# A two-layer block: routed rows taken and given back by a slot table inside the loop, and every second pair of middle scan states added by DMA

### What does this kernel compute?

```python
def step(h, inputs):                          # L0_attn, per token
    dt_t, B_t, C_t, x_t = inputs
    h = jnp.exp(dt_t[..., None] * A) * h + (dt_t * x_t)[..., None] * B_t[:, None, :]
    y = jnp.einsum('bdn,bn->bd', h, C_t)      # sum over 16 states
    return (h, y)
...
w, idx = jax.lax.top_k(logits, K)             # L0_ffn: K = 2 of E = 8
w = jax.nn.softmax(w, axis=-1)
gates = jnp.einsum('bske,bsk->bse', jax.nn.one_hot(idx, E, dtype=x.dtype), w)
h = xhat[:, :, None, :] * ln_g + ln_b
a = jax.nn.gelu(jnp.einsum('bseh,ehf->bsef', h, W1) + b1, approximate=False)
y = jnp.einsum('bsef,efh->bseh', a, W2) + b2
y = y + x[:, :, None, :]
out = jnp.einsum('bseh,bse->bsh', y, gates)
x = _layernorm(x + out)
```

### What was edited?

In the scan, a pair of a middle state (1 to 14) is added by DMA when the sum of state and pair number is odd: one pair of each such state, 56 in all instead of 32. There is a fourth buffer for the diagonals of B. In the routed part the rows are no longer scattered and the slots no longer cleared. A slot table (which token stands in each slot, with which gate) is made from one-hot tables and 32 matmuls. The loop gathers the rows of each tile from the normalised rows in DRAM, weighs the answer, and adds it by an indirect DMA to rows in DRAM that already hold X times its own factor. W2 (8 MB) is loaded in an earlier stage. Behind the loop X is read back.

```diff
-            DECAYS, STATES, READS, DIAGS = 3, 4, 3, 3
+            DECAYS, STATES, READS, DIAGS = 3, 4, 3, 4
...
-            SENT = (1, 5, 9, 13)
+            def is_sent(p):
+                n = state_of(p)
+                return 0 < n < NS - 1 and (n + p) % 2 == 1
...
-             (slots.rearrange("(p j) d -> p j d", p=P), zero[:].unsqueeze(1).broadcast_to([P, NT, D]), slots_zeroed)]
+             (W2[:].rearrange("p (e b) f -> p e b f", e=E), w["W2"], W2_loaded)]
...
# SyncE, stage ahead of the loop
-                    sp.dma_start(W2[:].rearrange("p (e b) f -> p e b f", e=E), w["W2"]).then_inc(W2_loaded, 16)
+                    for g in range(GROUPS):
+                        sp.wait_ge(hat_ready, (g + 1) * GT)
+                        sp.dma_start(hat_dram[g * GS:(g + 1) * GS, :].rearrange("(t p) d -> p t d", p=P),
+                                     hat[:, g * GT:(g + 1) * GT, :]).then_inc(stored, 16)
+                    for g in range(GROUPS):
+                        sp.wait_ge(owned, (g + 1) * GT)
+                        sp.dma_start(rows_out[g * GS:(g + 1) * GS, :].rearrange("(t p) d -> p t d", p=P),
+                                     X[:, g * GT:(g + 1) * GT, :]).then_inc(stored, 16)
+                    sp.dma_start(rows_out[S:S + P, :], X[:, 0, :]).then_inc(stored, 16)
+                    sp.wait_ge(expert_ready, 1)
+                    for h in range(2):
+                        load_W1(sp, h, h)
+                        load_b2(sp, h, h)
+                    sp.wait_ge(stored, (2 * GROUPS + 1) * 16)
# TensorE
+                    for c in range(2 * TILES):
+                        if c % TILES == 0:
+                            pe.wait_ge(info_ready, c // TILES + 1)
+                        last = nc.tensor.matmul(found_ps[:].rearrange("p v n -> p (v n)"), hot_place[:, c, :],
+                                                info[:, c, :, :].rearrange("p v n -> p (v n)"), start=(c == 0), stop=(c == 2 * TILES - 1))
+                    last.then_inc(found_ready, 1)
# ScalarE
+                    for t in range(TILES):
+                        nc.scalar.activation(X[:, t, :], X[:, t, :], ACT.Identity, scale=own[:, t:t + 1]).then_inc(owned, 1)
# VectorE: the slot table (TILES 16, NT 39, NV 5)
+                    for n in range(2):
+                        c = slice(n * TILES, (n + 1) * TILES)
+                        CN, CP, CVN = [P, TILES, NT], [P, TILES, P], [P, TILES, NV, NT]
+                        link(V.tensor_tensor(hot_tile[:, c, :], before_it[:, c].unsqueeze(2).broadcast_to(CN),
+                                             tile_base[:].unsqueeze(1).broadcast_to(CN), ALU.is_equal))
+                        link(V.tensor_tensor(hot_place[:, c, :], within[:, c].unsqueeze(2).broadcast_to(CP),
+                                             places[:].unsqueeze(1).broadcast_to(CP), ALU.is_equal))
+                        V.tensor_tensor(info[:, c, :, :], hot_tile[:, c, :].unsqueeze(2).broadcast_to(CVN),
+                                        values[:, c, :].unsqueeze(3).broadcast_to(CVN), ALU.mult).then_inc(info_ready, 1)
...
# GpSimd, the loop
-                            nc.gpsimd.indirect_dma_start(slots, bass.IndirectOffsetOnAxis(ap=position[:, n, t:t + 1], axis=0),
-                                                         hat[:, t, :], None).then_inc(scattered, 16)
+                    def gather(k):
+                        if k >= 2:
+                            pool.wait_ge(turned_ready, k - 1)
+                        nc.gpsimd.indirect_dma_start(rows[k % 2][:], None, hat_dram,
+                                                     bass.IndirectOffsetOnAxis(ap=take[:, k:k + 1], axis=0)).then_inc(rows_loaded[k % 2], 16)
+                    def give_back(k):
+                        pool.wait_ge(answer_kept, k + 2)
+                        if k:
+                            pool.wait_ge(stored[(k - 1) % 2], (k - 1) // 2 * 16 + 16)
+                        nc.gpsimd.indirect_dma_start(rows_out, bass.IndirectOffsetOnAxis(ap=give[:, k:k + 1], axis=0), answer[k % 2][:], None,
+                                                     compute_op=ALU.add).then_inc(stored[k % 2], 16)
+                    for k in range(4):
+                        gather(k)
+                    for k in range(NT):
+                        if k + 4 < NT:
+                            gather(k + 4)
+                        give_back(k)
# SyncE, the loop
-                        sp.dma_start(answers[bass.ds(k * P, P), :], answer[h][:]).then_inc(stored[h], 16)
+                    for k in range(2, NT):
+                        sp.wait_ge(product_ready, (k - 1) * 2)
+                        load_W1(sp, k, k % 2)
...
+                    for g in range(GROUPS):
+                        sp.dma_start(X[:, g * GT:(g + 1) * GT, :], rows_out[g * GS:(g + 1) * GS, :].rearrange("(t p) d -> p t d", p=P)).then_inc(rows_back[g], 16)
# VectorE, the loop
-                        nc.vector.tensor_tensor(answer[h][:], answer_ps[:, 0:D], b2[h][:], ALU.add).then_inc(answer_kept, 1)
+                        nc.vector.tensor_tensor(plain[:], answer_ps[:, 0:D], b2[h][:], ALU.add).then_inc(plain_ready, 1)
+                        dve.wait_ge(plain_ready, k + 1)
+                        if k >= 2:
+                            dve.wait_ge(stored[h], k // 2 * 16)
+                        nc.vector.tensor_scalar(answer[h][:], plain[:], share[:, k:k + 1], None, ALU.mult).then_inc(answer_kept, 1)
# behind the loop: the 32 gathers of answers and the weighing on VectorE go
-                            nc.gpsimd.indirect_dma_start(got[:, 2 * t + n, :], None, answers,
-                                                         bass.IndirectOffsetOnAxis(ap=position[:, n, t:t + 1], axis=0)).then_inc(fetched[t // GT], 16)
```

More of the change, by code:

```diff
@@ L422, in state_of @@
                 return p * PAIR % PER // IB
-            summed_by = list(itertools.accumulate(state_of(p) not in SENT for p in range(PAIRS_)))
-            sent_by = [sum(state_of(q) in SENT for q in range(p % STEP, p + 1, STEP)) for p in range(PAIRS_)]
+            def is_sent(p):
+                n = state_of(p)
+                return 0 < n < NS - 1 and (n + p) % 2 == 1
+            summed_by = list(itertools.accumulate(not is_sent(p) for p in range(PAIRS_)))
+            sent_by = [sum(is_sent(q) for q in range(p % STEP, p + 1, STEP)) for p in range(PAIRS_)]
             def of_unit(u):
@@ L478, in add_up @@
                     def add_up(p):
-                        if state_of(p) in SENT:
+                        if is_sent(p):
                             return
@@ L859, in route_ahead @@
     router_loaded = keep.enter_context(nc.semaphore("route_router_loaded"))
[L860 to L866, removed]
+    W2_loaded = keep.enter_context(nc.semaphore("route_W2_loaded"))
     ahead = [(rw[:], w["router_W"], router_loaded), (rb[:], w["router_b"], router_loaded),
-             (slots.rearrange("(p j) d -> p j d", p=P), zero[:].unsqueeze(1).broadcast_to([P, NT, D]), slots_zeroed)]
-    return (rw, rb, slots, router_loaded, slots_zeroed), ahead
+             (W2[:].rearrange("p (e b) f -> p e b f", e=E), w["W2"], W2_loaded)]
+    return (rw, rb, W2, router_loaded, W2_loaded), ahead
 HEADS = 16
@@ L914, in route_to_two @@
     NT = route_tiles(w)
-    rw, rb, slots, router_loaded, slots_zeroed = kept
+    rw, rb, W2, router_loaded, W2_loaded = kept
     BIG = 3.0e38
     hat = xT[:].rearrange("p b s -> p (b s)").rearrange("p (t d) -> p t d", d=D)
-    answers = nc.dram_tensor("route_answers", [NT * P, D], F32).ap()
+    hat_dram = nc.dram_tensor("route_hat", [S, D], F32).ap()
+    rows_out = nc.dram_tensor("route_rows_out", [S + P, D], F32).ap()
     with ExitStack() as outer:
@@ L922, in keep @@
             return outer.enter_context(nc.sbuf_tensor(f"route_{n}", shape, dt))
-        W2 = keep("W2", [P, E * FB, D])
-        gates = keep("gates", [P, 2, TILES])
-        position = keep("position", [P, 2, TILES], U32)
+        take = keep("take", [P, NT], U32)
+        give = keep("give", [P, NT], U32)
+        share = keep("share", [P, NT])
+        W1 = [keep(f"W1_{h}", [P, DB, FF]) for h in range(2)]
+        b2 = [keep(f"b2_{h}", [P, D]) for h in range(2)]
         expert = keep("expert", [P, NT], I32)
@@ L930, in route_to_two, with expert_of, load_W1, load_b2 @@
         b1 = keep("b1", [P, E, FB])
-        W2_loaded = outer.enter_context(nc.semaphore("route_W2_loaded"))
+        W1_loaded = [outer.enter_context(nc.semaphore(f"route_W1_loaded{h}")) for h in range(2)]
+        b2_loaded = [outer.enter_context(nc.semaphore(f"route_b2_loaded{h}")) for h in range(2)]
+        rows_back = [outer.enter_context(nc.semaphore(f"route_rows_back{g}")) for g in range(GROUPS)]
+        def expert_of(eng, k):
+            return eng.value_load(expert[0:1, bass.ds(k, 1)], min_val=0, max_val=E - 1)
+        def load_W1(sp, k, h):
+            e = expert_of(sp, k)
```

(125 more changed lines are left out.)

33 lines of the change are left out of this document (5 added, 28 removed).

### Where does the old version spend its time?

One profiled execution on the slowest core, in us unless ns is written; L12 is line 12 of the kernel. 1 busy time (PEld: TensorE's weight loads), 2 busy tenths in 40 slices (PEclk: granted clock), 3 DMA queues, 4 the chain that ended last, 5 costly groups with the idle time before them and its releaser, 6 DMA issues. The chain is left out here.

```text
span 2106.4 us, 31802 instructions
## 1 busy us (share of the span) xinstructions
PE 1741.0 (83%) x10347; PEld 1196.1 (57%) x10348; DVE 1162.5 (55%) x2139; ACT 893.4 (42%) x1640; POOL 492.7 (23%) x351
## 2 busy tenths in 40 slices
PE   5989999999869996099999747699997999932794
PEld 3357777777658994099999534133332333421573
DVE  5457787877644445000000255788886888768413
ACT  2376777776123334043443222056564656420011
POOL 0018888888301110500000323000000000000141
PEclk9789999999989998599999878699998999965697
DMA  2004343333130003355566462500202020020354
GB/s 74 3 16 91 81 94 82 85 81 85 31 134 1 0 0 161 133 177 199 194 197 207 143 155 76 169 26 2 55 3 56 2 56 2 1 80 0 108 167 125
DMA packets 88095, 176.47 MB, mean 84 GB/s; under 512 B 12978, under 2 KB 54412, under 8 KB 82332
## 3 DMA queue, kind: packets, MB, share of 16 engines
q1 hardware_dynamic: 73132, 145.61, 21.7%
q0 software_dynamic: 14848, 29.37, 6.9%
HBM read 122.16 MB, written 36.01 MB: 75 GB/s over the span
## 5 line engine op out<-in xcount | busy, mean ns | idle before, releaser
L1890 DVE TENSOR_REDUCE heads_partial<-heads_round 128x1 f32<-128x401 f32 (+11 forms) x715 | 369.9, 575 | 89.3 <-PE heads_round L1792 51.4
L587 POOL TENSOR_TENSOR mamba_read<-mamba_state,mamba_c_all 128x1024 f32<-128x1024 f32 x128 | 312.5, 2460 | 197.2 <-DVE mamba_state L567 153.6
L1874 ACT ACTIVATE heads_probs<-heads_scores 128x1024 f32<-128x1024 f32 (+4 forms) x296 | 260.3, 918 | 214.9 <-PE heads_scores L1824 107.5
L567 DVE TENSOR_TENSOR_SCAN mamba_state<-mamba_decay,mamba_a_log,mamba_ring 128x512 f32<-128x512 f32 x192 | 232.4, 1264 | 63.5 <-ACT mamba_decay L530 51.6
L1792 PE MATMUL heads_round<-heads_k,heads_q 96*128 96x401 bf16 (+11 forms) x715 | 227.2, 360 | 29.4 <-DVEq L1905 16.2
L530 ACT ACTIVATE mamba_decay<-mamba_dt,mamba_rate 128x512 f32<-128x512 f32 x256 | 184.5, 721 | 63.4 <-DVE mamba_state L567 58.9
L474 PEld LDWEIGHTS mamba_ring<-mamba_diag_b,mamba_x 128*128 128x128 f32 x1536 | 182.4, 192 | 33.9 <-issue 30.9
L1264 DVE TENSOR_TENSOR route_answer<-route_answer_ps,route_b 128x256 f32<-128x256 f32 x39 | 16.6, 424 | 322.0 <-PE route_answer_ps L1213 322.0
L474 PE MATMUL mamba_ring<-mamba_diag_b,mamba_x 128*128 128x128 f32 x1536 | 183.7, 275 | 2.2 <-DVE mamba_state L567 1.5
L1792 PEld LDWEIGHTS heads_round<-heads_k,heads_q 96*128 96x128 bf16 x715 | 63.5, 98 | 214.5 <-DVE heads_partial L1890 148.7
L486 PE MATMUL mamba_y_ps<-mamba_read,ident 128*128 128x512 f32 x384 | 180.5, 593 | 2.3 <-POOL mamba_read L587 2.3
(11 more groups left out here) (416 smaller groups left out, 2691.3 us busy)
## 6 DMA issues: line engine op xcount, KB each, us to landing
route_W<-in_L_ffn_W_dram SPq DMA_DIRECT2D x39, 1024.0 KB, 4.9
mamba_c_all<-mamba_spread SPq DMA_DIRECT2D x64, 256.0 KB, 3.4
mamba_inner<-mamba_read POOLq DMA_DIRECT2D x32, 512.0 KB, 5.6
heads_q<-heads_q SPq DMA_DIRECT2D x20, 384.0 KB, 5.9
heads_k<-heads_k SPq DMA_DIRECT2D x20, 300.2 KB, 8.5
route_slots<-route_zero SPq DMA_DIRECT2D x1, 4992.0 KB, 16.5
route_b<-in_L_ffn_b_dram SPq DMA_DIRECT2D x39, 128.0 KB, 2.9
route_rows<-route_slots SPq DMA_DIRECT2D x39, 128.0 KB, 4.6
```

Of the source, the lines that this page charges most:

```text
L567: nc.vector.tensor_tensor_scan(state[p % STATES][:, u % PAIR, :], decay[u % DECAYS][:], ring[:, slot_of_unit[u] % RING, :], carry[:, n, m: ...
L587: nc.gpsimd.tensor_tensor(read[p % READS][:], state[p % STATES][:], c_all[k % 2][:].unsqueeze(1).broadcast_to([P, PAIR, C]), ALU.mult).the ...
L1874: nc.scalar.activation(probs[u % 2][0:m, 2 * p:2 * p + 2, c:512], scores[p][0:m, :, c:512], ACT.Exp, scale=SCALE).then_inc(probs_ready, 1)
L1890: V.reduce_max(partial[:, j * GT + t, c:c + 1], source[:, 0:size], AX_X).then_inc(piece_done, 1)
```

### What were the times without the change?

| what | value |
|---|---|
| time, median of 3 runs | 2105.62 us (2103.61 to 2112.08) |
| profiled execution: own time / span | 2108.11 us / 2106.4 us |
| 161 to 555 us (scan): PE / DVE / ACT / POOL busy of 394.00 us | 385.44 / 303.12 / 268.71 / 330.46 us |
| reads of the scan on POOL (L587), first start to last end | 149.70 to 548.86 us |
| idle of POOL before those reads, waiting for PE's additions (L486) | 41.7 us |
| additions on PE (L486): count, busy | 384, 180.5 us |
| 846 to 891 us (scatter): PE / DVE / POOL busy of 45.00 us | 0.10 / 0.00 / 31.16 us |
| 891 to 1184 us (routed loop): PE / DVE / ACT busy of 293.00 us | 288.02 / 16.55 / 117.47 us |
| 1184 to 1245 us (combine): PE / DVE / POOL busy of 61.00 us, DMA share | 28.80 / 31.06 / 31.81 us, 0.77 |

### Did it help?

Change in run time: -1.6%.

The changed kernel takes 2074.4 us (median of 4 runs, 2073.4 to 2083.99); the kernel before takes 2108.85 us beside it (4 runs, 2103.61 to 2117.37). The ratio is 0.9842, with a 95% interval of 0.9802 to 0.9881. The profiled execution of the changed kernel took 2083.99 us (span 2082.3 us), the longest of its runs, so the traces differ by 24.1 us where the medians differ by 34.

A forecast was written before the change was run, and what follows sets the result against it. The prediction took TensorE to bind the scan before and GpSimd after, and TensorE to fill the routed loop. The scan's -5 us and 21 us won before the loop, the rest about even, gave -26 us: 2083 us, range 2062 to 2110.

The forecast's parts named there:

- Ahead of the loop, 46 us become about 25, 21 us won: Before the routed loop: scatters and reload (46 us) give way to one-hot tables, matmuls, a barrier and one gather; 21 us won.
- The scan gains only about 5 us, since the limit moves from TensorE to GpSimd: Scan: 48 additions leave TensorE (some 40 us), but 24 more sends cost GpSimd 35 us; put at -5 us.
- The loop keeps its pace: Routed loop: stays at 7.24 us a tile, since TensorE fills it and the second VectorE operation falls into its wait.
- The way to a slower time that the prediction named: Routed loop: each add waits for the one before; at 8.6 us an add, 53 us more, 2136 us; slower given 0.10.
- Behind the loop about even: Behind the routed loop: gathers into SBUF go, but the last add, its landing and 2 MB of X precede the key loads.
- The sum, -26 us to 2083 us: Whole kernel: -5 us in the scan and 21 us won before the loop, the rest about even; 2083 us.

### Why the prediction held, and what it left out

The main cause of the gain is the routed stage ahead of its loop. Before, GpSimd issued 32 indirect scatters 1.27 us apart, and the loop could load its first rows only behind them. After, VectorE builds a slot table in 19.1 us and the loop gathers its own rows. From the start of that stage to the first answer there were 90.0 us before and 66.7 us after. The routed part alone made the kernel 0.9857 of before (0.9824 to 0.9890), and 16 scatters fewer, with all else as before, started the loop 20 us earlier (67.4 us instead of 88 to 90). Loading W2 a stage earlier, alone, left the time as it was (0.9993).

Step by step:

- *Ahead of the loop, 46 us become about 25, 21 us won.* It became 24.0 us, and the stage won 23.3 us. The slot table with its matmuls was put at 18.5 us and took 19.1: 13.1 us for the one-hot tables, 6.0 for small links and waiting for the matmuls. The barrier and the first gather were put near 7 us and took 4.8. The extra 2 us lie between the first turn and the first answer, where TensorE's first products took 5.94 and 3.84 us instead of 6.51 and 5.47 us. In two other kernels with the old stage it took 87.8 and 87.9 us, so these 2 us are probably not the change's.
- *The scan gains only about 5 us, since the limit moves from TensorE to GpSimd.* The reads took 394.7 us instead of 399.2 us in the changed kernel, 397.0 us with the scan changed alone. Taking 48 additions off TensorE was put at 40 us; the profile, which has two records for each addition, shows 96 fewer and 41 us less of them, and TensorE in all lost 35.5 us of busy time and got 32.8 us of waiting for GpSimd. GpSimd's idle time, read as an eighth, was a sixth (63.5 of 394 us). Two middle states were put at 12.3 us of GpSimd and took 12.39. That the sends bind was shown: without them the reads took 356.4 us. That it is their issue and not their 28 MB was shown: with 8 KB instead of 512 KB each, 393.2 us. The Trainium skill says on its page "DMA: Bandwidth & Descriptors", section "SWDGE vs HWDGE vs iDMA", that transfers issued from GpSimd have their descriptors computed by its own cores, and that adding during a transfer is to be had only there. The traces agree as far as they go: all 56 sends stand in GpSimd's queue, at 1.20 us of the engine each, whatever their size.
- *The loop keeps its pace.* It kept 7.24 us a tile. The way to a slower time that the prediction named, adds waiting for the adds before them, did not come: an add landed 4.3 us after its issue, and all 39 were released by the answer.
- *Behind the loop about even.* 62.85 us became 62.28. No sum stood behind this. Reading X back delays the keys by 7 us, and the key stores pass in 9 us less.
- *The sum, -26 us to 2083 us.* This is where it fell short: the median was 2074.4 us, a gain of 31 to 34 us. The traces show 24.1 us, and the touched stretches agree with their terms; the sum has no term for what happens behind them, and the cross-attention there, whose code is the same, got faster. In the traces of the kernel before, of the one with only W2 moved and of the one with half the scatters, TensorE stands still at one place of it for 6.0, 5.7 and 6.0 us. In the five traces that have the new scan, the new routed part or both it does not. The cross-attention took 561.1, 561.3 and 564.8 us with this pause and 554.6 to 558.1 us without it, on average 6 us less, and the prediction missed 5 to 8 us. The granted clock does not explain it: its mean over this stage is 0.92 in the trace before, with the pause, and 0.92 with the scan changed alone, without it. Why the pause goes with the kernel is open. The profile shows nothing that TensorE waited for there, and no run was made for it.

In the one trace of the changed kernel this gain is hidden. A fall of the clock cost 3.6 us in another stage (below), and the stage behind the cross-attention took 251.1 us instead of 248.3. Its other runs, of which there is no trace, were 9 to 11 us shorter, and what they did differently is not shown. That the traces' 24.1 us come so near the predicted 26 is in part luck.

### What carries over to other kernels?

Before moving work off the busiest engine, count what the move costs the engine that gives the order: here 35 us less of TensorE cost 24 sends on GpSimd, and 4.5 us were left. For transfers that GpSimd issues beside its other work, count issues before bytes: here 8 KB and 512 KB cost it the same. Where a stage must finish many serial issues before the next can start, let the consumer fetch its own rows by a table, one issue a step inside a loop that has the engine free.

### What did the runs show of the hardware that was not expected?

TensorE's clock fell in one trace at a place where it did not fall in the seven others, which run the same instructions there. In the profiled execution of the changed kernel the second of two equal groups of matmuls in the self-attention behind the routed stage took 10.18 us instead of 7.13 us, after a pause of 1.70 us; in the kernel before, as in the six other traces, both took 7.13 us, the second after a pause of 1.71 us. The timeline, then busy times and clock by slices of 4 us (the clock is the figure before the DMA share):

```profile
1236.19 7.13 PE L1487 MATMUL one_product<-xT,one_both 128*128 x16 [0.89 <-ACT one_both L1524]
...
1247.73 10.18 PE L1487 MATMUL one_product<-xT,one_both 128*128 x16 [1.70 <-ACT X L1528]
```
```profile
1241.00:1245.00 4.00, 3.26 (x15) 1.76 (x14) 1.87 (x3) 0.66 (x1) 0.00 (x0) 1.00 0.00 0
1245.00:1249.00 4.00, 2.30 (x10) 1.55 (x11) 2.81 (x8) 1.39 (x2) 0.00 (x0) 0.76 0.00 0
1249.00:1253.00 4.00, 4.00 (x5) 1.42 (x5) 0.00 (x0) 0.00 (x0) 0.00 (x0) 0.50 0.00 0
```

The granted clock was 1.00 (2.4 GHz) in the slice up to the pause, 0.76 in the slice of the pause and 0.50 (1.2 GHz) in the next. That stage took 43.36 us from one normalisation to the next in this execution, 39.74 us before and 39.3 to 40.3 us in the other traces.

TensorE can also stand still for 6 us with nothing in the profile to wait for, and do so in some kernels and not in others. The cross-attention behind the stage just shown works in two passes over the heads. Where the second pass begins, TensorE pauses for 4.7 to 5.3 us in all eight traces. In three it pauses a second time, four matmul records later: 5.97 us in the kernel before (first two lines), and not in the changed kernel (last two). "issue" means that the profile shows nothing the engine waited for.

```profile
1595.88 0.61 PE L1821 MATMUL heads_scores<-heads_q,heads_k 99*128 99x512 bf16 x1 [4.97 <-issue]
...
1603.10 0.57 PE L1792 MATMUL heads_round<-heads_k,heads_q 96*128 96x470 bf16 x1 [5.97 <-issue]
```
```profile
1575.36 0.61 PE L1864 MATMUL heads_scores<-heads_q,heads_k 99*128 99x512 bf16 x1 [5.34 <-issue]
...
1576.39 0.60 PE L1835 MATMUL heads_round<-heads_k,heads_q 96*128 96x470 bf16 x1
```
